# Patch-routed convolution on one core: the patch write moved to SyncE's queue, image load and store behind the reads, expert picks later, filler matmuls on TensorE

## The chip, the core and the metric

The kernel runs on one core of a Trainium2 chip. Its time is the device time of one launch, in microseconds. The kernel before takes 194.21 us (median of three runs, 193.75 to 195.1).

## What is computed

The input is a batch of 32 images of 32 channels, 32 x 32 pixels, fp32. It is normalised per image and channel, padded, and cut into 5 x 5 overlapping patches of 10 x 10 pixels per image. Each patch picks one of 8 experts from the mean of its pixels; that expert is a 3 x 3 convolution from 32 to 32 channels with bias and relu. The result is weighted with the expert's probability and added to the input.

```python
patched = patchify(x, PS)
feat = patched.mean(axis=(2, 3))
logits = feat @ Wg + bg
probs = jax.nn.softmax(logits, axis=-1)
routing = jax.nn.one_hot(jnp.argmax(logits, axis=-1), E, dtype=probs.dtype) * probs
y = conv_general_dilated(patched, w_, (1, 1), 'SAME', ...); relu(y + b_)
combined = jnp.einsum('ne,encij->ncij', routing, outs)
x = x + L0_conv(_gn(x), ...)
```

The reshapes of the reference mix patches and channels: patches are laid out as (patch, channel) in one flat order, which is why the normalised patches travel through device memory.

## The kernel before

The batch is worked off in 8 groups of 4 images (GI = 4, GROUPS = 8); 4 images by 32 channels fill the 128 partitions. One group's convolution is a **turn** of TensorE: 25 patches in 5 lots of 5 (lot 0 to lot 4). The steps of a group g:

- `load_x(g)` (L165, SyncE's queue) brings 512 KB of input into XT. The first four are issued at the start. `load_x(g + 3)` is issued in turn g, from turn 1 on.
- `statistics(g)` (VectorE, L266) waits for that load, `root(g)` (ScalarE), `deviation(g)` (VectorE, L273 to L278), `normalise(g)` and `windows(g)` (ScalarE, L423 and L434) then make WIND, the patches in SBUF. `write_windows(g)` (L455) sends WIND, 1,250 KB, to device memory, asked for on ScalarE's queue. Three buffers there take turns.
- `gate(g)` (VectorE, L282 to L296), `logits` (TensorE, L505), `routing` and `probability` (VectorE, L301 to L314, with `exponent` on ScalarE, L428), `picks` (TensorE, L511 and L513) and `selection` (VectorE, L323 and L325) yield the index of each patch's weights. ScalarE and GpSimd copy these weights into WS (L442 and L223), lot by lot.
- `read_upper(g, part)` (L175) reads the patches back from device memory into 32 partitions of XG, four DMAs for each of three parts: part 0 holds lots 0 and 1, part 1 lots 2 and 3, part 2 lot 4. `shift(g, part)` (L145), two DMAs from SBUF to SBUF, makes the two copies of them that lie one and two rows further on. It waits until the part's reads have landed; lots 0, 2 and 4 wait until the part's copies have.
- `conv` (TensorE, L523), 60 matmuls a lot, on four column groups of the array. VectorE turns each lot out of PSUM (`turn_lot`, L331). When all five are out, `weigh` (L338, L342) and `add` (L348) finish the group, and `store(g)` (L179) sends it out.

The order on each engine is written out by hand. SyncE's queue holds reads, copies, image loads and stores in one row, and an instruction there that waits holds up all behind it. In turn g SyncE asks for the reads of part 0 of g + 1 (once lot 1 of turn g is done), `load_x(g + 3)`, `store(g - 1)`, the copies of part 0 of g + 1, the reads of parts 1 and 2 (once lots 3 and 4 are done), and their copies. VectorE's row in turn g is: `routing(g + 1)`, `deviation(g + 2)`, `probability(g + 1)`, lot 4 of g - 1, `weigh(g - 1)`, `selection(g + 1)`, `add(g - 1)`, lot 0, `gate(g + 2)`, lot 1, `statistics(g + 3)`, lots 2 and 3. TensorE's turn is lot 0, `picks`, lots 1 to 4, `logits`. The picks wait for `pick_ready`, which `probability` raises.

Of the kernel before, what the change touches and what calls it, by code (L numbers as in the profile page):

```python
# [8 lines left out]
NP = NB * NB  # L9
# [32 lines left out]
LOWERS = 16 * (TAPS - 1)  # L42
FIRSTS = 16 * TAPS * GI - LOWERS
SPREAD = KEEP * KEEP


FIRST_SP = [(0, b) for b in range(GI)] + [(1, 0), (1, 1)]
# [5 lines left out]
def build(nc, x, wgs, wtab, ones, consts, out):  # L53
# [3 lines left out]
    with ExitStack() as ctx:  # L57
# [33 lines left out]
        PARTS = sb("PARTS", [128, SEG * SPREAD])  # L91

        conv_bank = [bank(f"conv_bank{i}") for i in range(NCB)]
        logit_bank, pick_bank = bank("logit_bank"), bank("pick_bank")

        windows_dram = [nc.dram_tensor(f"windows{u}", (GI * C * NP, WIN * WIN), fp32).ap() for u in range(WB)]

# [49 lines left out]
        def patches_of_image():  # L147
            return (WIND[:].rearrange("p (v h r s) -> p v h r s", v=NB, h=NB, r=WIN),
                    bass.AP(XN, 0, [[PITCH * PITCH, 128], [PS * PITCH, NB], [PS, NB], [PITCH, WIN], [1, WIN]]))

        def lay_even(e):
            return (bass.AP(WP, e * E * PAIR, [[E * E * PAIR, KP], [PAIR, E], [1, NW]]),
                    bass.AP(BLK, e * NW, [[H * W, KP], [0, E], [1, NW]]))
# [8 lines left out]
        @block.sync  # L162
        def _(sp):
            def load_x(g):
                sp.dma_start(XT[g % XB][:], x_rows[g]).then_inc(x_loaded[g % XB], 16)  # L165

            def read_upper(g, part):
                first, last = PART[part] * LOT, PART[part + 1] * LOT
                sp.wait_ge(windows_written, 16 * (g + 1))
                if g > 0:  # L170
                    sp.wait_ge(conv_done, LOTS * (g - 1) + PART[part + 1])
                for b in range(GI):
                    rows = bass.AP(XG, (b * NP + first) * PATCH, [[ROWS * KEPT, C], [PATCH, last - first], [1, PATCH]])
                    source = windows_dram[g % WB].rearrange("(b n j) w -> b j n w", b=GI, j=C)[b]
                    sp.dma_start(rows, source[:, first:last]).then_inc(upper_loaded[part], 16)  # L175

            def store(g):
                sp.wait_ge(out_ready, 2 * (g + 1))
                sp.dma_start(out_rows[g], XT[g % XB][:]).then_inc(out_stored, 16)  # L179

            def store_half(g, q):
                sp.wait_ge(out_ready, 2 * g + q + 1)
                sp.dma_start(out_rows[g][:, q * HALF:(q + 1) * HALF],
                             XT[g % XB][:, q * HALF:(q + 1) * HALF]).then_inc(out_stored, 16)

            load_x(0)
            load_x(1)
            load_x(2)
            load_x(3)
            read_first(sp, FIRST_SP)  # L190
            read_upper(0, 1)
            read_upper(0, 2)
            shift(sp, 0, 1)
            shift(sp, 0, 2)
            for g in range(GROUPS):
                if g + 1 < GROUPS:
                    read_upper(g + 1, 0)
                if g > 0 and g + 3 < GROUPS:
                    if g + 3 >= XB:
                        sp.wait_ge(out_stored, 16 * (g + 3 - XB + 1))  # L200
                    load_x(g + 3)
                if g > 0:
                    store(g - 1)
                if g + 1 < GROUPS:
                    shift(sp, g + 1, 0)
                    read_upper(g + 1, 1)
                    read_upper(g + 1, 2)
                    shift(sp, g + 1, 1)
                    shift(sp, g + 1, 2)
            for q in range(2):  # L210
                store_half(GROUPS - 1, q)
            sp.wait_ge(out_stored, 16 * (GROUPS + 1))
# [42 lines left out]
        def _(dve):  # L255
# [118 lines left out]
            selection(0)  # L374
            gate(1)
            statistics(2)

            for g in range(GROUPS):
                if g + 1 < GROUPS:
                    routing(g + 1)  # L380
                if g + 2 < GROUPS:
                    deviation(g + 2)
                if g + 1 < GROUPS:
                    probability(g + 1)
                else:
                    nc.vector.memset(SPARE[:, LOTS:LOTS + 1], 0.0).then_inc(pick_ready, 1)
                if g > 0:
                    turn_lot(g - 1, LOTS - 1)
                    weigh(g - 1)
                if g + 1 < GROUPS:  # L390
                    selection(g + 1)
                if g > 0:
                    add(g - 1)
                turn_lot(g, 0)
                if g + 2 < GROUPS:
                    gate(g + 2)
                else:
                    nc.vector.memset(SPARE[:, LOTS + GROUPS - g:LOTS + GROUPS - g + 1], 0.0).then_inc(gate_ready, 1)
                turn_lot(g, 1)
                if g + 3 < GROUPS:  # L400
                    statistics(g + 3)
                turn_lot(g, 2)
                turn_lot(g, 3)
# [6 lines left out]
        def _(act):  # L410
# [31 lines left out]
                    last = nc.scalar.copy(WS[:, at % RING, i, :], WP[:, bass.ds(index[i], PAIR)])  # L442
                last.then_inc(act_copied[lot], 1)

            def write_windows(g):
                act.wait_ge(windows_ready, g + 1)
                if g >= WB:
                    for part in range(1, SPLITS):
                        act.wait_ge(upper_loaded[part], UPPERS * (g - WB + 1))
                    if g > WB:  # L450
                        act.wait_ge(upper_loaded[0], UPPERS * (g - WB))
                    else:
                        act.wait_ge(first_loaded, FIRSTS)
                        act.wait_ge(lower_loaded[0], LOWERS)
                act.dma_start(windows_dram[g % WB].rearrange("(p k) w -> p (k w)", k=NP), WIND[:]  # L455
                              ).then_inc(windows_written, 16)

            act.dma_start(WT, wtab).then_inc(table_loaded, 16)
            act.dma_start(CONST[:], consts).then_inc(small_loaded, 16)
            act.dma_start(WGS[:], wgs.rearrange("p (m k) -> p m k", k=NP)).then_inc(small_loaded, 16)  # L460
# [6 lines left out]
            act.wait_ge(pads_set, 1)  # L467
            normalise(0)
            windows(0)
            write_windows(0)  # L470
            for e in ACT_LAYS[2:]:
                last = nc.scalar.copy(*lay_odd(e))
            last.then_inc(pairs_laid, 1)
# [4 lines left out]
            act.wait_ge(pairs_laid, 3)  # L478
            act.wait_ge(index_ready, 1)
            copies(0, 0)  # L480
            write_windows(1)
            for lot in range(1, LOTS - 1):
                copies(0, lot)
            root(2)
            for g in range(GROUPS):
                copies(g, LOTS - 1)
                if g + 1 < GROUPS:
                    exponent(g + 1)
                if g + 2 < GROUPS:
                    normalise(g + 2)  # L490
                    windows(g + 2)
                    write_windows(g + 2)
                if g + 1 < GROUPS:
                    act.wait_ge(index_ready, g + 2)
                    for lot in range(LOTS - 1):
# [6 lines left out]
        def _(pe):  # L502
# [6 lines left out]
            def picks():  # L509
                for i in range(SEG):  # L510
                    nc.tensor.matmul(pick_bank[:, i:i + 1], CONST[0:GN, C_OWN + 128 * i:C_OWN + 128 * (i + 1)],  # L511
                                     PROB[0:GN], start=True, stop=True)
                nc.tensor.matmul(pick_bank[0:1, 8:8 + INDICES], LPICK[0:GN], CONST[0:GN, C_PAIR:C_PAIR + INDICES],  # L513
                                 start=True, stop=True).then_inc(pick_done, 1)

            def conv(n):
                lot = n // LOT
# [18 lines left out]
            with nc.tensor.Fori(1, GROUPS + 1) as turn:  # L536
                for lot in range(LOTS):
# [5 lines left out]
                    for n in range(lot * LOT, (lot + 1) * LOT):  # L543
                        last = conv(n)
                    last.then_inc(conv_done, 1)
                    if lot == 0:
                        pe.wait_ge(pick_ready, turn)
                        pe.wait_ge(own_ready, turn)
                        picks()
                    if lot == LOTS - 1:  # L550
                        pe.wait_ge(gate_ready, turn)
                        logits()


def constants(bg):
# [59 lines left out]
```

## Time and profile before

| | |
|---|---|
| median of 3 runs | 194.21 us (193.75 to 195.1) |
| the profiled execution's own time | 192.22 us |
| its span, first to last instruction | 190.4 us |
| busy: TensorE matmuls, VectorE, ScalarE, GpSimd | 100.0, 120.7, 90.0, 75.0 us |
| mean granted TensorE clock | 0.866 of full speed |
| DMA | 50.93 MB, mean 267 GB/s |

No engine is busy for more than 63% of the span. A matmul's busy time is no measure of TensorE at its peak, since matmuls overlap. The time is thus read from the chain of waits and from the rows of a single turn. The profiled execution took 192.22 us, 1.8 us more than its span, and lies 2.0 us under the median of the unprofiled runs.

### The profile page before, as it was taken

The page shows a single profiled execution, that of the slowest core. Times are in us where ns is not written, and L with a number is a line of the kernel's source. Part 1 is how long each engine was busy: PE and PEld are TensorE (multiplying, and loading weights), DVE is VectorE, ACT ScalarE, POOL GpSimd, SP SyncE. Part 2 cuts the span into 40 slices and gives each one's busy share as a digit, 9 for nine tenths or more (in the row PEclk, how much of TensorE's full clock was granted, in tenths as well). Part 3 has the DMA queues.
Part 4 walks back from the last instruction along what each step waited for, and adds up shares of the span by engine and source line. Part 5 has one row for each costly group of instructions (what it writes and reads, how often), then busy time and mean ns, then how long its engine had stood idle before and what let it go on. Part 6 is the DMA issues. An engine that isn't in the chain of part 4 may idle for free.

```text
span 190.4 us, 11462 instructions
## 1 busy us (share of the span) xinstructions
PE 100.0 (53%) x4894; PEld 94.3 (50%) x4894; DVE 120.7 (63%) x271; ACT 90.0 (47%) x252; POOL 75.0 (39%) x236
## 2 busy tenths in 40 slices
PE   0003161284988612974098507862496466939740
PEld 0002061283878612974098407852486466938730
DVE  4699960293189529890889258952999229393274
ACT  2594143875485257425582368435654450760000
POOL 0760355465322446036613444245604760855000
PEclk9999999579669995799669975999589969987996
DMA  5974998248679998799979997999899889798602
GB/s 185 507 304 187 224 360 312 96 165 218 226 183 412 255 333 237 291 325 283 309 238 385 221 368 174 418 257 334 248 355 322 285 213 333 226 292 257 248 0 110
DMA packets 40545, 50.93 MB, mean 267 GB/s; under 512 B 31024, under 2 KB 33200, under 8 KB 39472
## 3 DMA queue, kind: packets, MB, share of 16 engines
q1 hardware_dynamic: 36880, 37.73, 63.3%
q10 hardware_dynamic: 3648, 13.02, 18.3%
q8 instruction: 5, 0.08, 0.2%
q14 instruction: 12, 0.10, 0.1%
HBM read 17.32 MB, written 14.43 MB: 167 GB/s over the span
## 4 chain that ended last, share of the span: by engine, by line
DMA 35%; SPq 22%; PE 21%; DVE 9%; issue 6%; ACTq 3%; ACT 3%; DVEq 0%
DMA XG<-windows 18%; PE conv_bank L523 18%; SPq L175 18%; DMA XG<-XG 15%; SPq L145 4%; DMA XT<-x 2%; PE pick_bank L511 2%; ACT WS L442 2%; ACTq L135 2%; DVE STATS L266 1%; ACTq L125 1%; DVE BLK L338 1%; DVE WP L361 1%; DVE ROWSUM L282 1%; DVE BLK L342 1%
## 5 line engine op out<-in xcount | busy, mean ns | idle before, releaser
L523 PE MATMUL conv_bank<-XG,WS 128*32 128x64 f32 x4800 | 88.1, 240 | 53.0 <-DMA XG<-XG 48.7
L523 PEld LDWEIGHTS conv_bank<-XG,WS 128*32 128x32 f32 x4800 | 82.6, 124 | 56.1 <-DMA XG<-XG 51.3
L223 POOL COPY WS<-WP 128x192 f32 x200 | 61.3, 355 | 92.9 <-issue 78.3
L442 ACT COPY WS<-WP 128x192 f32 x200 | 54.5, 348 | 68.2 <-issue 49.9
L331 DVE STREAM_TRANSPOSE YT<-conv_bank 128x320 f32<-128x320 f32 x40 | 19.5, 501 | 15.1 <-PE conv_bank L523 15.1
L266 DVE BATCH_NORM_STATS2 STATS<-XT 128x6 f32<-128x512 f32 x16 | 10.2, 680 | 24.4 <-DMA XT<-x 24.4
L338 DVE STREAM_TRANSPOSE BLK<-YT 128x1024 f32<-128x1024 f32 x8 | 17.7, 2218 | 1.1
L434 ACT COPY WIND<-XN 128x2500 f32<-128x2500 f32 x7 | 16.6, 2370 | 0.2
L505 PE MATMUL logit_bank<-GATE,CONST 128*100 128x8 f32 x40 | 5.8, 253 | 20.7 <-DVE GATE L296 20.7
L505 PEld LDWEIGHTS logit_bank<-GATE,CONST 128*100 128x100 f32 x40 | 4.9, 188 | 21.7 <-issue 15.6
L282 DVE TENSOR_REDUCE ROWSUM<-XN 128x136 f32<-128x1360 f32 x8 | 12.2, 1528 | 0.0
L511 PE MATMUL pick_bank<-PROB,CONST 100*128 100x1 f32 x36 | 7.3, 307 | 9.2 <-DVE PROB L314 9.2
L423 ACT ACTIVATE XN<-XT,NEGMR,RSTD 128x1024 f32<-128x1024 f32 x8 | 10.2, 1274 | 4.0 <-DVE NEGMR L278 3.8
L348 DVE TENSOR_TENSOR XT<-BLK,XT 128x256 f32<-128x256 f32 x32 | 11.8, 423 | 0.1
L511 PEld LDWEIGHTS pick_bank<-PROB,CONST 100*128 100x128 f32 x36 | 6.6, 259 | 10.6 <-DVE PROB L314 9.6
L342 DVE SCALAR_TENSOR_TENSOR BLK<-BLK,PBM 128x1024 f32<-128x1024 f32 x8 | 9.8, 1229 | 0.3
L243 POOL COPY WP<-BLK 128x768 f32<-128x768 f32 x8 | 6.9, 907 | 5.3 <-DMA BLK<-wtab 5.3
L273 DVE TENSOR_SCALAR NEWT<-ROOT,VAR 128x1 f32<-128x1 f32 x8 | 2.1, 267 | 7.8 <-ACT ROOT L415 7.8
L314 DVE RECIPROCAL PROB<-LSUM 100x1 f32<-100x1 f32 x8 | 1.3, 162 | 6.6 <-ACT LEXP L428 6.6
L287 DVE TENSOR_REDUCE SUMS<-ROWSUM 128x25 f32<-128x250 f32 x8 | 5.0, 629 | 0.3
L294 DVE TENSOR_TENSOR PROD<-WGS,SUMS 128x400 f32<-128x400 f32 x8 | 4.6, 575 | 0.3
L296 DVE TENSOR_REDUCE GATE<-PROD 128x16 f32<-128x400 f32 x8 | 4.6, 570 | 0.3
(37 smaller groups left out, 49.4 us busy)
## 6 DMA issues: line engine op xcount, KB each, us to landing
XG<-XG SPq DMA_DIRECT2D x30, 490.0 KB, 3.7
windows<-WIND ACTq DMA_DIRECT2D x8, 1250.0 KB, 6.7
XG<-windows SPq DMA_DIRECT2D x60, 125.0 KB, 4.0
XT<-x SPq DMA_DIRECT2D x8, 512.0 KB, 5.9
XG<-XG SPq DMA_DIRECT2D x16, 240.0 KB
out<-XT SPq DMA_DIRECT2D x7, 512.0 KB, 6.3
XG<-windows SPq DMA_DIRECT2D x32, 62.5 KB, 2.6
XG<-ones ACTq DMA_DIRECT2D x1, 1250.0 KB, 11.1
```

The lines of the kernel that those rows point to most:

```text
L175: sp.dma_start(rows, source[:, first:last]).then_inc(upper_loaded[part], 16)
L223: last = nc.gpsimd.tensor_copy(WS[:, at % RING, ACT_PAIRS + i, :], WP[:, bass.ds(index[i], PAIR)])
L266: last = nc.vector.bn_stats(STATS[:, 6 * h:6 * h + 6], XT[g % XB][:, HALF * h:HALF * (h + 1)])
L282: nc.vector.tensor_reduce(bass.AP(ROWSUM, 0, [[NB * PITCH, 128], [NB, H + 2], [1, KEEP]]), bass.AP(XN, 0, [[PITCH * PITCH, 128], [PITCH, H ...
L331: nc.vector.transpose(to, conv_bank[at % NCB][:, 0:LOT * PIX].rearrange("p (n s q) -> p n s q", s=2, q=SQ)).then_inc(bank_free[lot], 1)
L338: then_next(nc.vector.transpose(BLK[:].rearrange("p (v h s q) -> p v h s q", v=KEEP, h=KEEP, s=2), blocks))
L342: then_next(nc.vector.scalar_tensor_tensor(patches, patches, 0.0, prob, ALU.max, ALU.mult))
L348: last = nc.vector.tensor_tensor(rows, strip, rows, ALU.add)
L434: nc.scalar.copy(*patches_of_image()).then_inc(windows_ready, 1)
L442: last = nc.scalar.copy(WS[:, at % RING, i, :], WP[:, bass.ds(index[i], PAIR)])
L511: nc.tensor.matmul(pick_bank[:, i:i + 1], CONST[0:GN, C_OWN + 128 * i:C_OWN + 128 * (i + 1)], PROB[0:GN], start=True, stop=True)
L523: last = nc.tensor.matmul(o, WS[:, lot, n % LOT * 2 + b // 2, column:column + C], taps, start=kx == 0, stop=kx == TAPS - 1)
```

## The change

Five edits are made together.

1. `write_windows` for groups 2 to 7 is asked for by SyncE, right behind the four reads of part 0. ScalarE keeps those for groups 0 and 1. The waits of the function stay as they are.
2. SyncE asks for the copies of part 0 and the reads of parts 1 and 2 right behind the write. `load_x(g + 3)` and `store(g - 1)` come after these reads and ahead of the copies of parts 1 and 2.
3. The picks of a turn stand behind lot 1, no longer behind lot 0.
4. For turn 0 `routing(1)`, `probability(1)` and `deviation(2)` stand ahead of the loop, in this order, and ScalarE makes `exponent(1)` and `root(2)` behind the weight copies of lot 1, ahead of those of lots 2 and 3.
5. Behind the logits of each turn stand four matmuls with constants, 32 columns of weights by 512 of data, whose output (a bank of its own) nobody reads.

```diff
+WARM = 4
+        def write_windows(engine, g):
+            engine.wait_ge(windows_ready, g + 1)
...
+            engine.dma_start(windows_dram[g % WB].rearrange("(p k) w -> p (k w)", k=NP), WIND[:]
+                          ).then_inc(windows_written, 16)
...
             for g in range(GROUPS):
                 if g + 1 < GROUPS:
                     read_upper(g + 1, 0)
+                if g + 2 < GROUPS:
+                    write_windows(sp, g + 2)
+                if g + 1 < GROUPS:
+                    shift(sp, g + 1, 0)
+                    read_upper(g + 1, 1)
+                    read_upper(g + 1, 2)
                 if g > 0 and g + 3 < GROUPS:
...
                     store(g - 1)
                 if g + 1 < GROUPS:
-                    shift(sp, g + 1, 0)
-                    read_upper(g + 1, 1)
-                    read_upper(g + 1, 2)
                     shift(sp, g + 1, 1)
                     shift(sp, g + 1, 2)
...
             statistics(2)
+            routing(1)
+            probability(1)
+            deviation(2)
 
             for g in range(GROUPS):
-                if g + 1 < GROUPS:
+                if 0 < g and g + 1 < GROUPS:
                     routing(g + 1)
-                if g + 2 < GROUPS:
+                if 0 < g and g + 2 < GROUPS:
                     deviation(g + 2)
-                if g + 1 < GROUPS:
+                if 0 < g and g + 1 < GROUPS:
                     probability(g + 1)
...
-            write_windows(1)
-            for lot in range(1, LOTS - 1):
-                copies(0, lot)
+            write_windows(act, 1)
+            copies(0, 1)
+            exponent(1)
             root(2)
+            copies(0, 2)
+            copies(0, 3)
             for g in range(GROUPS):
                 copies(g, LOTS - 1)
-                if g + 1 < GROUPS:
+                if 0 < g and g + 1 < GROUPS:
                     exponent(g + 1)
                 if g + 2 < GROUPS:
                     normalise(g + 2)
                     windows(g + 2)
-                    write_windows(g + 2)
...
+            def warm():
+                for _ in range(WARM):
+                    nc.tensor.matmul(warm_bank[0:C, :], CONST[:, 0:C], CONST[:, 0:HALF], start=True, stop=True)
...
-                    if lot == 0:
+                    if lot == 1:
                         pe.wait_ge(pick_ready, turn)
                         pe.wait_ge(own_ready, turn)
                         picks()
                     if lot == LOTS - 1:
                         pe.wait_ge(gate_ready, turn)
                         logits()
+                        warm()
```

SyncE's queue in one steady turn of the kernel before, from the reads of part 0 to the next ones. XT<-x is the load of an image group, out<-XT a store, XG<-windows reads of patches, XG<-XG copies.

```order
L175 DMA XG<-windows 32x10x100 x4
L165 DMA XT<-x 128x1024
L179 DMA out<-XT 128x1024
L145 DMA XG<-XG 32x4x980 x2
L175 DMA XG<-windows 32x10x100 x4
L175 DMA XG<-windows 32x5x100 x4
L145 DMA XG<-XG 32x4x980 x2
L145 DMA XG<-XG 32x4x480 x2
```

The same stretch after the change (its lines have other numbers: L189 is the read, L146 the copy, L179 the load, L193 the store, L162 the write).

```order
L189 DMA XG<-windows 32x10x100 x4
L162 DMA windows<-WIND 128x2500
L146 DMA XG<-XG 32x4x980 x2
L189 DMA XG<-windows 32x10x100 x4
L189 DMA XG<-windows 32x5x100 x4
L179 DMA XT<-x 128x1024
L193 DMA out<-XT 128x1024
L146 DMA XG<-XG 32x4x980 x2
L146 DMA XG<-XG 32x4x480 x2
```

Between the reads of part 0 and the image load there stand now the write, two copies and eight reads; before, nothing.

TensorE's loop of one turn before, where 60 matmuls are a lot:

```order
L523 MATMUL conv_bank<-XG,WS 32x64 x60
L511 MATMUL pick_bank<-PROB,CONST 128x1 x2
L513 MATMUL pick_bank<-CONST,LPICK 1x57
L523 MATMUL conv_bank<-XG,WS 32x64 x240
L505 MATMUL logit_bank<-GATE,CONST 100x8 x2
```

And after:

```order
L535 MATMUL conv_bank<-XG,WS 32x64 x120
L519 MATMUL pick_bank<-PROB,CONST 128x1 x2
L521 MATMUL pick_bank<-CONST,LPICK 1x57
L535 MATMUL conv_bank<-XG,WS 32x64 x180
L513 MATMUL logit_bank<-GATE,CONST 100x8 x2
L526 MATMUL warm_bank<-CONST 32x512 x4
```

The picks stand one lot later, and the filler closes the turn.

## Rows read from the trace of the kernel before

**Rows 1.** The page's first line: span and instructions.
```profile
span 190.4 us, 11462 instructions
```
**Rows 2.** The page's chain that ended last, shares of the span by engine.
```profile
DMA 35%; SPq 22%; PE 21%; DVE 9%; issue 6%; ACTq 3%; ACT 3%; DVEq 0%
```
**Rows 3.** Timeline of TensorE: start us, length us, operation, [idle before <-releaser]; turns 3 and 4.
```profile
98.14 0.81 PE L511 MATMUL pick_bank<-PROB,CONST 100*128 100x1 f32 x4
...
98.98 1.85 PE L523 MATMUL conv_bank<-XG,WS 128*32 128x64 f32 x117
...
106.76 1.88 PE L523 MATMUL conv_bank<-XG,WS 128*32 128x64 f32 x120 [1.79 <-DMA XG<-XG]
108.57 0.52 PE L505 MATMUL logit_bank<-GATE,CONST 128*100 128x8 f32 x4
115.32 3.43 PE L523 MATMUL conv_bank<-XG,WS 128*32 128x64 f32 x120 [6.22 <-DMA XG<-XG]
```
**Rows 4.** Timeline of SyncE's queue: issue start us, time taken by the issues.
```profile
48.01 1.25 SPq L145 DMA_DIRECT2D XG<-XG  x2
...
100.95 4.73 SPq L175 DMA_DIRECT2D XG<-windows  x4
105.72 0.60 SPq L165 DMA_DIRECT2D XT<-x  x1
...
110.27 1.26 SPq L145 DMA_DIRECT2D XG<-XG  x2
111.63 6.04 SPq L175 DMA_DIRECT2D XG<-windows  x8
117.71 3.23 SPq L145 DMA_DIRECT2D XG<-XG  x4
...
160.23 2.72 SPq L175 DMA_DIRECT2D XG<-windows  x4
...
165.45 1.25 SPq L145 DMA_DIRECT2D XG<-XG  x2
```
**Rows 5.** Timeline of VectorE: the four awaited statistics at hand, and turn 3 between.
```profile
69.97 1.29 DVE L266 BATCH_NORM_STATS2 STATS<-XT 128x6 f32<-128x512 f32 x2 [5.39 <-DMA XT<-x]
...
90.96 1.29 DVE L266 BATCH_NORM_STATS2 STATS<-XT 128x6 f32<-128x512 f32 x2 [5.64 <-DMA XT<-x]
...
95.84 0.16 DVE L314 RECIPROCAL PROB<-LSUM 100x1 f32<-100x1 f32 x1 [0.41 <-ACT LEXP L428]
...
100.14 0.21 DVE L323 TENSOR_SCALAR IDX<-pick_bank 1x57 int32<-1x57 f32 x1
...
105.19 0.57 DVE L296 TENSOR_REDUCE GATE<-PROD 128x16 f32<-128x400 f32 x1
...
111.55 1.29 DVE L266 BATCH_NORM_STATS2 STATS<-XT 128x6 f32<-128x512 f32 x2 [5.36 <-DMA XT<-x]
...
132.17 1.29 DVE L266 BATCH_NORM_STATS2 STATS<-XT 128x6 f32<-128x512 f32 x2 [5.49 <-DMA XT<-x]
```
**Rows 6.** Timeline of ScalarE: the issue of the patch write, turns 0 and 3.
```profile
40.11 0.33 ACTq L455 DMA_DIRECT2D windows<-WIND  x1
...
99.42 0.34 ACTq L455 DMA_DIRECT2D windows<-WIND  x1
```
**Rows 7.** Timeline of TensorE, turn 0.
```profile
26.08 3.43 PE L523 MATMUL conv_bank<-XG,WS 128*32 128x64 f32 x120 [0.47 <-DMA XG<-windows]
36.76 1.02 PE L511 MATMUL pick_bank<-PROB,CONST 100*128 100x1 f32 x4 [7.25 <-DVE PROB L314]
```
**Rows 8.** Timeline of TensorE, the last turn.
```profile
170.12 3.33 PE L523 MATMUL conv_bank<-XG,WS 128*32 128x64 f32 x120 [3.20 <-DMA XG<-XG]
...
177.22 5.25 PE L523 MATMUL conv_bank<-XG,WS 128*32 128x64 f32 x360 [1.23 <-DMA XG<-XG]
```
**Rows 9.** Stretch: length, busy us of each engine (instructions), granted clock, DMA share, GB/s.
```profile
101.00:105.00 4.00, 3.56 (x240) 3.40 (x240) 3.93 (x8) 1.37 (x5) 1.52 (x5) 1.00 1.02 381
```
**Rows 10.** The page's DMA issues: count, KB each, median us from issue to landing.
```profile
windows<-WIND ACTq DMA_DIRECT2D x8, 1250.0 KB, 6.7
```

More of the change, by code:

```diff
@@ L93, in build @@
         conv_bank = [bank(f"conv_bank{i}") for i in range(NCB)]
-        logit_bank, pick_bank = bank("logit_bank"), bank("pick_bank")
+        logit_bank, pick_bank, warm_bank = bank("logit_bank"), bank("pick_bank"), bank("warm_bank")
         windows_dram = [nc.dram_tensor(f"windows{u}", (GI * C * NP, WIN * WIN), fp32).ap() for u in range(WB)]
@@ L149, in patches_of_image @@
                     bass.AP(XN, 0, [[PITCH * PITCH, 128], [PS * PITCH, NB], [PS, NB], [PITCH, WIN], [1, WIN]]))
+        def write_windows(engine, g):
+            engine.wait_ge(windows_ready, g + 1)
+            if g >= WB:
+                for part in range(1, SPLITS):
+                    engine.wait_ge(upper_loaded[part], UPPERS * (g - WB + 1))
+                if g > WB:
+                    engine.wait_ge(upper_loaded[0], UPPERS * (g - WB))
+                else:
+                    engine.wait_ge(first_loaded, FIRSTS)
+                    engine.wait_ge(lower_loaded[0], LOWERS)
+            engine.dma_start(windows_dram[g % WB].rearrange("(p k) w -> p (k w)", k=NP), WIND[:]
+                          ).then_inc(windows_written, 16)
         def lay_even(e):
@@ L376, in _ @@
             statistics(2)
+            routing(1)
+            probability(1)
+            deviation(2)
             for g in range(GROUPS):
-                if g + 1 < GROUPS:
+                if 0 < g and g + 1 < GROUPS:
                     routing(g + 1)
-                if g + 2 < GROUPS:
+                if 0 < g and g + 2 < GROUPS:
                     deviation(g + 2)
-                if g + 1 < GROUPS:
+                if 0 < g and g + 1 < GROUPS:
                     probability(g + 1)
-                else:
+                if g + 1 == GROUPS:
                     nc.vector.memset(SPARE[:, LOTS:LOTS + 1], 0.0).then_inc(pick_ready, 1)
@@ L443, in copies @@
                 last.then_inc(act_copied[lot], 1)
[L445 to L456, printed above, removed]
             act.dma_start(WT, wtab).then_inc(table_loaded, 16)
@@ L469, in _ @@
             windows(0)
-            write_windows(0)
+            write_windows(act, 0)
             for e in ACT_LAYS[2:]:
```

## Prediction, made before the changed kernel was run

> **What bounds the kernel now.** I read the chain that ended last first: DMA and SyncE's queue hold 57% of the span of 190.4 us, TensorE 21% [rows 1, 2]. So the order of requests decides, and not the arithmetic. Then I laid the timelines of one turn side by side. Lot 1 of turn 3 ends at 98.98 + 1.85 = 100.83, and SyncE asks for the reads of the next part 0 at 100.95 [rows 3, 4]. They have landed when the copies are asked for, at 110.27, and the copies have landed when TensorE starts the next turn at 115.32, after 6.22 us of idling. Reads 9.3 us, copies 5.05, and lot 0, the picks and lot 1 about 6.1 make a closed loop of 20.5 us. Of this the reads are the swollen term: they take 9.3 us here and 165.45 - 160.23 = 5.2 us in turn 6, where neither a patch write nor an image load runs beside them [rows 4].
>
> The second thing to see is on VectorE. The awaited statistics start at 69.97, 90.96, 111.55 and 132.17, some 20.7 us apart, each after about 5.4 us of idling for the image load asked for in the same turn [rows 5]. These 5.4 us cost nothing today. But behind the statistics stand, in VectorE's fixed row, lots 2 and 3, the routing, the picks' input, the next selection and the next gate. Call the start of such a statistics X. In turn 3 `probability` ends at X + 5.04 (95.84 + 0.16 - 90.96), selection starts at X + 9.18 and the gate ends at X + 14.8 [rows 5]. ScalarE asks for the patch write at 99.42 = X + 8.46 [rows 6].
>
> **Edits 1 and 2, the steady turns.** The gain that they could bring: the write no longer runs beside the reads of part 0, and the load and store no longer stand ahead of the copies of part 0. The reads should come down from 9.3 towards 5.2 us, up to 4.1 us a turn. The copies then stand behind the write in one queue. In the stretch where write and copies were moving together 381 GB/s were reached at a full DMA share [rows 9]; 1,250 KB at that rate are 3.4 us, half of the 6.7 us median to landing [rows 10]. Most of the gain of the reads is thus given back to the copies.
>
> More weighty is what the image load is put behind. It closes a loop of its own, from X to the next X:
> - X to the write's issue 8.46 + 0.34 [rows 6], since SyncE now waits here for WIND;
> - two copy issues 1.36 (110.27 to 111.63), eight read issues 6.04 + 0.04 [rows 4]. The reads of parts 1 and 2 also wait for lots 3 and 4. With picks at X + 5.04 to X + 5.9 and lots of 1.85 each, lot 3 ends at X + 9.6 and lot 4 at X + 11.5, so they are ready in time. If TensorE is at the lower clock level (1.2 GHz; 3.43 for a lot [rows 3]), 1.6 us later, still nearly covered;
> - issue of the load at X + 16.2, then its landing. Before it was 111.55 - 105.72 = 5.8 us [rows 4, 5], with reads, write and store about it. The nearest row from below is the copies of turn 6, 980 KB in 170.12 - 165.45 = 4.7 us with 1.25 of issue in it, so 3.4 us from the last issue [rows 4, 8]. I take 5.0: the store now stands behind it, but write, copies and reads ahead of it in the same queue, some 3,000 KB in 7.4 us, at 381 GB/s 7.9 us and more at the reads' pace.
>
> The sum is 21.2 us, against 20.7 now: +0.5 us a turn. It is passed three times, from X of group 4 to X of group 7. The ends are 19.6 (landing in 3.4) and 25.3 us: were the eight read issues paced like the four at 100.95, 1.18 us each where 0.75 is normal [rows 4], 3.5 us would come on top, and 0.6 for the slower landing. So the loop through part 0, which the edits relieve, ceases to decide, and the load loop takes its place at nearly the same length.
>
> The Trainium skill, "DMA: Bandwidth & Descriptors", section "Issuing engines are not separate DMA queues", says that transfers asked for by different engines end up on the same 16 DMA engines and interleave. By it the move of the write saves no transfer time and only settles who comes first. The full share in [rows 9] agrees.
>
> **Edit 4, and where the first X lies.** In turn 0 TensorE idles 7.25 us ahead of the picks [rows 7]. This goes: lots 0 and 1 end near 31.5 to 33 instead of 41. But the copies of part 0 of group 1 now wait on SyncE for WIND of group 2. ScalarE delivers that at 40.1 [rows 6]; its weight copies, unchanged in number, set this time. So the copies' issue comes at 40.5 instead of 48.01 [rows 4], 7.5 us earlier. From there: 1.36 + 6.0 brings 47.9, two for the reads to land, 3.3 for four copy issues, 53.2. Reads of part 0 of group 2 land after 5.2 (9.3 at worst), 58.4; copies and reads 7.4, 65.8; landing 5.0: X of group 4 at 70.8 (69 to 75), against 69.97. What turn 0 gains is eaten because the load stands 7.4 us of issues further back.
>
> **Edit 3** costs nothing on its own. In steady turns selection starts at X + 9.18 because VectorE is busy with `weigh`, and picks end by X + 5.9. Its cover is those 3 us; with it gone the gate, and so the logits, would be late. It takes 0.9 us out of the way to lot 1's end, which is no longer on the deciding loop.
>
> **Edit 5** is filler. Lots after 6.22 and after 3.20 us of idling ran at the lower level (3.43 and 3.33 us), a lot after 1.79 at the upper (1.88) [rows 3, 8]. The filler's length is bounded by a lot: 15 matmuls of 64 columns in each column group in 1.85 us, so 2,048 columns in one group take 3.95 us, and 7.3 at the lower level. Logits now follow the gate at X + 14.8, end at X + 15.3, and the filler at X + 19.3. That is later than the copies of part 0 land: write issued X + 8.8, 3.4 us for it, some 5 for the copies, X + 17.2. The filler holds lot 0 up by 2 us and gives back 1.6 by the clock. In the load loop neither counts; in the last turns both do.
>
> The page "TensorE: Matmul & The Clock Gate", its section on the idle and busy states, of the Trainium skill says that work releases the throttle and idling restores it. By it the filler should make lot 0 fast, if nothing else holds lot 0 up. The rows on lots after an idle time agree.
>
> **The last turns,** counted from X of group 7. Turn 6 starts at X + 19.3, its lot 1 ends 3.7 later, reads of part 0 land 5.2 after that (28.2), copies 4.7 (32.9); but lots 2 to 4 and the filler of turn 6 keep TensorE until about 34. Meanwhile SyncE: 28.2 + 1.36 + 6.04 + 0.6 (store) = 36.2, copies of part 1 land at 40.9, lots 2 to 4 take 5.25 [rows 8] (6.9 if slow), and from their end to the end of the span it is 190.4 - 182.5 = 7.9. That gives 54.1 to 55.7, taken 54.8. Before it is 190.4 - 132.17 = 58.2.
>
> **Sum.** 70.8 + 3 x 21.2 + 54.8 = 189.2 us of span against 190.4, a gain of 1.2 us. With 1.8 us outside the span and the 2.0 by which the median lies above the profiled execution this is 193.0 us. About 1% is what a measurement of this kernel tells from no change (its three runs spread over 0.7%), so this is within it.
>
> **Rivals.**
> - *The load loop sets the pace at about 21 us, as summed.* Chance 0.42. Its own range is a span of 186.5 to 191.5, or 190.3 to 195.3 us.
> - *Slower: SyncE's reads are held back behind the write.* The eight reads of parts 1 and 2 now queue behind 1,250 KB of write and 980 KB of copies. For it: 1.18 us per read at 100.95, when copies were queued ahead. Against it: 0.75 at 111.63, right behind 980 KB of copies [rows 4]. Its whole price is 3.5 us in each of three passes, and about as much once before X of group 4; at half of it 7 us, span 196, time 200. It decides from about 0.9 us a read upward. Chance 0.25.
> - *Faster: the load lands quickly and early.* With 3.4 us to landing, the loop is 19.6 us; X of group 4 at 69.2 and the load loop give 69.2 + 58.8 + 54.8 = 182.8; with half of it 186, time 188 to 190. For it: the reads' 5.2 in turn 6. Against it: 3,000 KB ahead in the same queue. Chance 0.21.
> - *The filler runs at the lower level.* Before the logits TensorE idles from X + 11.5 to X + 14.8, 3.3 us, and 3.20 was enough for a slow lot [rows 8]. The filler would take up to 7.3 instead of 3.95, so turns 6 and 7 start 3.4 later: span 192.6 to 196, time about 197. Against it: TensorE also waits for the picks, and lots that run slowly end later and shorten that idling. Chance 0.12.
>
> **How the numbers follow.** Of the first case about 0.17 lies over 1% below 194.2, 0.23 within 1% and 0.02 above; the faster rival adds 0.21 to the first; the last two cases give 0.08 within and 0.29 above. Faster 0.38, same 0.31, slower 0.31. The range from 188 to 200 us leaves out a tenth at either end.
>
> **What would show it.** Right: statistics of groups 5, 6 and 7 some 21 us apart, each after idle time of VectorE for the load; the load's issue at X + 16; picks that now wait for `probability`; the copies of part 0 near 40.5 in turn 0; reads of part 0 landing in 5 to 7 us; lot 0 at 1.9 us after filler that ends right ahead of it. Wrong: loads less than 4 us from issue to landing, read issues above 0.9 us each, filler of 6 us or more. The prediction falls most easily by the landing time of the load and the pace of the issues, since each counts three times.

## The result, and the profile after

The changed kernel takes 200.72 us (median of ten runs, 198.95 to 204.68) against 193.81 for the kernel before in the same number of runs. The ratio is 1.047, 95% interval 1.040 to 1.054; here and below ratios are taken over the executions within 1.5% of each kernel's fastest, since executions of one kernel scatter by a few per cent, and so they differ from the ratios of the medians. The change makes the kernel slower by 4.7%; the forecast was 193.0, no change, in a range that ends at 200. The profiled execution took 202.36 us, 1.6 us more than the median, and its span is 200.5. The times of the experiments below are medians. Beside them the kernel before took 193.67, 195.22 or 192.92 us, by the chip, so ratios compare versions better than times do.

The page of the changed kernel: the first line, DMA and TensorE clock in 40 slices, and the chain by engine and line.

```profile
span 200.5 us, 11590 instructions
...
PEclk9999999996699997579967969889985999799699
DMA  5974998488639979689893989689993989679302
...
DMA 29%; SPq 24%; PE 20%; DVE 9%; ACT 8%; issue 7%; ACTq 1%; DVEq 0%
SPq L189 19%; PE conv_bank L535 16%; DMA XT<-x 12%; DMA XG<-XG 7%; DMA windows<-WIND 7%; ACT WIND L454 4%; DMA XG<-windows 3%; DVE STATS L283 3%; PE warm_bank L526 3%; SPq L146 2%; ACT XN L443 2%; SPq L136 2%; ACT WS L462 1%; ACTq L126 1%; DVE BLK L355 1%
```

By engine the chain moved little [rows 2]: DMA holds 29% of it for 35, ScalarE 8% for 3. By line it moved more: the image load XT<-x holds 12% of it, for 2% before, and ScalarE's making of WIND and VectorE's statistics are on it. That is the load loop of the prediction. VectorE's timeline shows its period. These are the awaited statistics, with the idle time before each in brackets; they answer to [rows 5].

```profile
77.14 1.29 DVE L283 BATCH_NORM_STATS2 STATS<-XT 128x6 f32<-128x512 f32 x2 [11.70 <-DMA XT<-x]
...
99.77 1.29 DVE L283 BATCH_NORM_STATS2 STATS<-XT 128x6 f32<-128x512 f32 x2 [7.75 <-DMA XT<-x]
...
122.00 1.29 DVE L283 BATCH_NORM_STATS2 STATS<-XT 128x6 f32<-128x512 f32 x2 [7.39 <-DMA XT<-x]
...
144.75 1.29 DVE L283 BATCH_NORM_STATS2 STATS<-XT 128x6 f32<-128x512 f32 x2 [7.61 <-DMA XT<-x]
```

They lie 22.6, 22.2 and 22.8 us apart, where 20.7 was the figure before and 21.2 the forecast. The first comes at 77.1 instead of the 70.8 that was forecast. SyncE's queue over one such period, which answers to [rows 4]:

```profile
78.25 2.75 SPq L189 DMA_DIRECT2D XG<-windows  x4
85.28 0.33 SPq L162 DMA_DIRECT2D windows<-WIND  x1
85.66 2.05 SPq L146 DMA_DIRECT2D XG<-XG  x2
88.84 6.07 SPq L189 DMA_DIRECT2D XG<-windows  x8
94.96 0.60 SPq L179 DMA_DIRECT2D XT<-x  x1
95.60 0.43 SPq L193 DMA_DIRECT2D out<-XT  x1
96.07 4.32 SPq L146 DMA_DIRECT2D XG<-XG  x4
100.49 2.99 SPq L189 DMA_DIRECT2D XG<-windows  x4
```

With X = 77.14: the write is asked for at X + 8.1, the load at X + 17.8, and it lands in 99.77 - 94.96 = 4.8 us. Between the reads of part 0, issued by 81.0, and the write SyncE stands still for 4.3 us, for 4.1 of them waiting for WIND. TensorE's timeline, turns 1 to 3, answers to [rows 3]:

```profile
65.53 3.62 PE L526 MATMUL warm_bank<-CONST 128*32 128x512 f32 x8
70.43 3.56 PE L535 MATMUL conv_bank<-XG,WS 128*32 128x64 f32 x240 [1.28 <-DMA XG<-XG]
81.92 1.01 PE L519 MATMUL pick_bank<-PROB,CONST 100*128 100x1 f32 x4 [7.93 <-DVE PROB L331]
...
82.98 7.44 PE L535 MATMUL conv_bank<-XG,WS 128*32 128x64 f32 x357
91.64 0.52 PE L513 MATMUL logit_bank<-GATE,CONST 128*100 128x8 f32 x4 [1.22 <-DVE GATE L313]
```

The idle time ahead of lot 0, 6.2 us before [rows 3], is down to 1.28 in turn 2, and lots 0 and 1 run fast: 3.56 us for the two. But TensorE now idles 7.93 us ahead of the picks, for VectorE's `probability`, and what follows starts at the lower clock level: 7.44 us for three lots, which take 5.2 at the upper.

### The profile page after: what moved, and what is told of

Read it like the earlier page. It is cut to its first block, busy times and chain, and to the rows that moved or that the text cites. A ratio compares the mean times of both kernels' runs of the same rounds, so it can differ in the third digit from the quotient of the medians.

```text
span 200.5 us, 11590 instructions
## 1 busy us (share of the span) xinstructions
PE 128.3 (64%) x4958; PEld 100.6 (50%) x4958; DVE 119.9 (60%) x271; ACT 89.7 (45%) x252; POOL 76.9 (38%) x236
## 4 chain that ended last, share of the span: by engine, by line
DMA 29%; SPq 24%; PE 20%; DVE 9%; ACT 8%; issue 7%; ACTq 1%; DVEq 0%
SPq L189 19%; PE conv_bank L535 16%; DMA XT<-x 12%; DMA XG<-XG 7%; DMA windows<-WIND 7%; ACT WIND L454 4%; DMA XG<-windows 3%; DVE STATS L283 3%; PE warm_bank L526 3%; SPq L146 2%; ACT XN L443 2%; SPq L136 2%; ACT WS L462 1%; ACTq L126 1%; DVE BLK L355 1%
## 5 line engine op out<-in xcount | busy, mean ns | idle before, releaser
L240 POOL COPY WS<-WP 128x192 f32 x200 | 62.9, 361 | 103.4 <-issue 70.4
L535 PE MATMUL conv_bank<-XG,WS 128*32 128x64 f32 x4800 | 86.1, 238 | 14.9 <-issue 9.6
L535 PEld LDWEIGHTS conv_bank<-XG,WS 128*32 128x32 f32 x4800 | 82.4, 121 | 20.7 <-issue 13.8
L526 PE MATMUL warm_bank<-CONST 128*32 128x512 f32 x64 | 32.3, 653 | 0.0
L513 PE MATMUL logit_bank<-GATE,CONST 128*100 128x8 f32 x40 | 6.1, 261 | 27.8 <-DVE GATE L313 27.8
L526 PEld LDWEIGHTS warm_bank<-CONST 128*32 128x32 f32 x64 | 6.9, 118 | 18.3 <-issue 18.2
L433 ACT ACTIVATE LN<-VAR 128x1 f32<-128x1 f32 x8 | 1.6, 199 | 21.3 <-DVE VAR L286 21.2
L359 DVE SCALAR_TENSOR_TENSOR BLK<-BLK,PBM 128x1024 f32<-128x1024 f32 x8 | 10.0, 1250 | 0.3
L340 DVE TENSOR_SCALAR IDX<-pick_bank 1x57 int32<-1x57 f32 x8 | 1.6, 205 | 7.4 <-PE pick_bank L521 7.2
```

The source lines that it names most:

```text
L240: last = nc.gpsimd.tensor_copy(WS[:, at % RING, ACT_PAIRS + i, :], WP[:, bass.ds(index[i], PAIR)])
L526: nc.tensor.matmul(warm_bank[0:C, :], CONST[:, 0:C], CONST[:, 0:HALF], start=True, stop=True)
L535: last = nc.tensor.matmul(o, WS[:, lot, n % LOT * 2 + b // 2, column:column + C], taps, start=kx == 0, stop=kx == TAPS - 1)
```

## Experiments

Is it the load's place behind the eight reads, or the filler, or another edit? The first four kernels undo a single step of the change or make a single one alone.

**The load put back.** SyncE asks for the load right behind the reads of part 0; the rest stays changed.

```diff
                 if g + 1 < GROUPS:
                     read_upper(g + 1, 0)
+                if g > 0 and g + 3 < GROUPS:
...
+                    load_x(g + 3)
                 if g + 2 < GROUPS:
                     write_windows(sp, g + 2)
...
-                if g > 0 and g + 3 < GROUPS:
...
-                    load_x(g + 3)
                 if g > 0:
                     store(g - 1)
```

> The changed kernel with one step put back: SyncE asks for the image load right behind the reads of part 0, ahead of the patch write, as before; all else stays changed. Theory A (the load behind write, copies and eight reads sets the pace): the four awaited statistics, 22.2 to 22.8 us apart in the changed kernel, come 19 to 20.5 us apart, VectorE's idling for the load falls from 37.1 us in all to under 15, and the time falls by 7 us or more, to 193 or below. Theory B (filler and TensorE's stall in turn 0 cost the time): under 2 us of change, about 199 to 201.

Measured: 190.56 us, 0.981 of the kernel before (0.963 to 0.998), 10 us less than the changed kernel by the medians. VectorE's timeline of this version:

```profile
67.92 1.28 DVE L283 BATCH_NORM_STATS2 STATS<-XT 128x6 f32<-128x512 f32 x2 [2.16 <-DMA XT<-x]
...
87.72 1.29 DVE L283 BATCH_NORM_STATS2 STATS<-XT 128x6 f32<-128x512 f32 x2 [1.44 <-DMA XT<-x]
...
107.52 1.29 DVE L283 BATCH_NORM_STATS2 STATS<-XT 128x6 f32<-128x512 f32 x2 [1.27 <-DMA XT<-x]
```

They lie 19.8 us apart, and the first comes 9.2 us earlier. Theory A holds: with this one request back in its old place the whole loss is gone.

**Without the filler.** `WARM = 0` in the changed kernel.

> The changed kernel without the four filler matmuls. Theory A (load order): the statistics stay 22 to 22.8 us apart; only turn 0 (filler of 4.9 us ahead of turn 1) and the last two turns can gain, 2 to 5 us in all, time 196 to 199. Theory B (filler holds every turn up): 3 us or more of gain in each steady turn, time 190 or below. Theory C (the filler pays by the clock): slower than the changed kernel.

Measured: 198.5 us, ratio 1.042 (1.032 to 1.051). The period stays 22.6 us, as the load loop demands:

```profile
72.14 1.29 DVE L283 BATCH_NORM_STATS2 STATS<-XT 128x6 f32<-128x512 f32 x2 [11.19 <-DMA XT<-x]
...
94.78 1.29 DVE L283 BATCH_NORM_STATS2 STATS<-XT 128x6 f32<-128x512 f32 x2 [7.47 <-DMA XT<-x]
...
117.39 1.29 DVE L283 BATCH_NORM_STATS2 STATS<-XT 128x6 f32<-128x512 f32 x2 [7.49 <-DMA XT<-x]
```

The first is 5.0 us earlier than with filler. Not all of that is the filler's: lot 4 of turn 0, which ends before any filler runs, already ends 1.4 us earlier in this execution (47.95 for 49.35). From there to the end of lot 1 of turn 1 it is 6.0 us without and 9.3 us with filler, so 3.3 us are the filler's, all of them ahead of group 4's load and none in the steady turns. In the time the filler's cost is not clear of noise: the medians differ by 2.2 us, but the intervals of the two ratios overlap.

**The order alone.** The kernel before, with load and store moved behind the reads of parts 1 and 2, nothing else.

```diff
+                if g + 1 < GROUPS:
+                    shift(sp, g + 1, 0)
+                    read_upper(g + 1, 1)
+                    read_upper(g + 1, 2)
                 if g > 0 and g + 3 < GROUPS:
...
                     store(g - 1)
                 if g + 1 < GROUPS:
-                    shift(sp, g + 1, 0)
-                    read_upper(g + 1, 1)
-                    read_upper(g + 1, 2)
                     shift(sp, g + 1, 1)
```

> The kernel before with only the image load and the store moved behind the reads of parts 1 and 2; the write stays with ScalarE, no filler, picks behind lot 0. Theory A: this alone makes the kernel before slower, statistics 22 us apart or more against 20.7, time 198 to 206. Picks behind lot 0 then wait for probability ahead of lot 1, so the reads of part 0 are late too. If the load order is not the cause: 192 to 195.

Measured: 226.65 us, ratio 1.190 (1.179 to 1.201), far more than the 198 to 206 expected. The statistics lie 27.8 us apart (79.72, 107.54, 135.31, 163.28). TensorE's timeline of this version tells why:

```profile
99.86 3.43 PE L524 MATMUL conv_bank<-XG,WS 128*32 128x64 f32 x120 [4.55 <-DMA XG<-XG]
...
112.39 1.02 PE L512 MATMUL pick_bank<-PROB,CONST 100*128 100x1 f32 x4 [9.11 <-DVE PROB L315]
```

With the picks behind lot 0, lot 1 waits for `probability`, and the reads of the next part 0 wait for lot 1. The two loops are chained into one. The version with the picks put back, below, tests this.

**Early picks' input for turn 0 alone,** edit 4 made in the kernel before.

```diff
+            routing(1)
+            probability(1)
+            deviation(2)
...
-            for lot in range(1, LOTS - 1):
-                copies(0, lot)
-            root(2)
+            copies(0, 1)
+            exponent(1)
+            root(2)
+            copies(0, 2)
+            copies(0, 3)
```

> The kernel before with only the early picks' input for turn 0 (routing 1, probability 1, deviation 2 ahead of the loop, exponent and root on ScalarE earlier). The 7.25 us that TensorE idles ahead of the picks of turn 0 go; copies of part 0 of group 1, asked for at 48.0, move to 41 to 44. Expected gain 3 to 7 us, time 187 to 191, if TensorE's stall inside lot 4 of turn 0 does not grow; if it grows from 0.4 to 5 us as in the changed kernel, a gain of 0 to 3 us.

Measured: 190.98 us, ratio 0.985 (0.967 to 1.003), which includes no change. TensorE's timeline of turn 0 in this version, against [rows 7]:

```profile
29.33 0.61 PE L516 MATMUL pick_bank<-PROB,CONST 100*128 100x1 f32 x4
...
41.67 1.99 PE L528 MATMUL conv_bank<-XG,WS 128*32 128x64 f32 x127 [1.25 <-issue]
49.44 0.85 PE L528 MATMUL conv_bank<-XG,WS 128*32 128x64 f32 x19 [5.78 <-issue]
50.22 0.84 PE L510 MATMUL logit_bank<-GATE,CONST 128*100 128x8 f32 x4
```

The 7.25 us ahead of the picks are gone. In their stead a stall of 5.78 us stands in the midst of lot 4, where nothing but matmuls of the lot stand and no semaphore is waited for. In the kernel before, the idle time at this matmul is 0.4 us, but 2.69 us stand at another one, 127 matmuls ahead of it; in lots 2 to 4 of turn 0 such stalls come to 3.8 us there and to 7.7 here. The copies of part 0 of group 1 were asked for at 39.36, earlier than the 41 to 44 expected, and yet only half of the 7.25 us reaches the first awaited statistics (66.39 for 69.97), and 1.2 us the end of the span (189.2 for 190.4).

**What that stall is.** The changed kernel has it too, 4.96 us. Here SyncE in turn 0 waits until all lots are done before it asks for the write and what is behind it.

```diff
+                if g == 0:
+                    sp.wait_ge(conv_done, LOTS)
                 if g + 2 < GROUPS:
                     write_windows(sp, g + 2)
```

> The changed kernel, but in turn 0 SyncE waits until all five lots are done before it asks for the write of group 2, the copies and the reads behind it. It is to tell what TensorE's stall of 5.0 us inside lot 4 of turn 0 is, where no semaphore stands between the matmuls. Theory: the instructions of the loop's end are fetched over the same DMA engines and wait behind write and copies. Then the stall shrinks to under 2 us. If it is something on TensorE itself, it stays at 4 to 5.5 us. The whole time is no matter here.

TensorE's timeline of turn 0, first of the changed kernel, then of this version (a single run, 202.62 us):

```profile
41.55 1.99 PE L535 MATMUL conv_bank<-XG,WS 128*32 128x64 f32 x127 [2.14 <-issue]
48.50 0.85 PE L535 MATMUL conv_bank<-XG,WS 128*32 128x64 f32 x19 [4.96 <-issue]
49.28 0.84 PE L513 MATMUL logit_bank<-GATE,CONST 128*100 128x8 f32 x4
50.05 4.87 PE L526 MATMUL warm_bank<-CONST 128*32 128x512 f32 x7
```

```profile
41.91 1.99 PE L537 MATMUL conv_bank<-XG,WS 128*32 128x64 f32 x127 [2.14 <-issue]
45.57 0.53 PE L537 MATMUL conv_bank<-XG,WS 128*32 128x64 f32 x19 [1.67 <-issue]
```

The stall comes at the same matmul and shrinks from 4.96 to 1.67 us. Traffic during the stall is not what sets its length. In the changed kernel the DMA share is 0.95 in it (columns as in [rows 9]):

```profile
43.60:48.50 4.90, 0.00 (x1) 0.00 (x1) 0.64 (x2) 1.79 (x8) 1.50 (x5) 0.81 0.95 297
```

In the quiet version it is 0.00 in the 1.67 us, and in the kernel before it is 0.91 in the 0.43 us. What the matmuls wait for stands in the page's list of DMA queues:

```profile
q8 instruction: 5, 0.08, 0.2%
```

These are five packets of instructions, 0.02 MB each. The DMA view, taken in steps of 0.1 us, shows when they move. In the changed kernel the last one before the stall's end moves at 46.0, and the matmuls go on at 48.50; in the quiet version it moves at 43.2, and they go on at 45.57. In all fourteen traces the last stall of turn 0 ends 2.2 to 2.7 us after such a packet.

How long the packet takes to come follows the traffic ahead of it. From the end of the stall before, at 41.55, it is 4.5 us in the changed kernel, at a DMA share of 0.99. It is 1.3 us in the quiet version and 1.2 us in the kernel before, both at a share of 0.00. So I read the stall as a fetch of instructions that waits behind the DMA traffic; it appears only on the first pass through the loop. The fixed distance to the packet in all traces bears this out, though no run changed the fetch itself. Without any traffic a stall of 1.7 us is left. Whether the stall costs time is open: in the quiet version SyncE's queue was held back too, and the load of group 4 was asked for at 72.67, where it was 72.47.

**The picks back behind lot 0,** in the changed kernel (`if lot == 0:`).

> The changed kernel with the picks back behind lot 0. Theory A: the wait for probability (X + 5) then stands ahead of lot 1 too, so the reads of part 0 join the load loop: statistics 26 to 28 us apart instead of 22.5, time 212 to 222. If the picks' place costs nothing, as the prediction had it for edit 3: 199 to 202.

Measured: 222.58 us, ratio 1.135 (1.124 to 1.146), just above the 212 to 222 expected. The statistics lie 27.4, 27.0 and 27.4 us apart. Inside this change edit 3 is worth 17 us by the ratios and 22 us by the medians: it is what keeps the load loop and the loop through part 0 apart.

**The picks alone,** behind lot 1, in the kernel before (`if lot == 1:`).

> The kernel before with the picks behind lot 1 and nothing else. The reads of part 0 are on the loop that decides there, and the picks' 0.9 us leave it: 0.5 to 0.9 us less a turn over five turns, and in turn 0 the 7.25 us of idling ahead of the picks no longer hold lot 1 and the reads back. Time 186 to 191. By the prediction's reading (edit 3 takes 0.9 us off a way that does not decide after the change) it says nothing of before; if it is worth nothing, 193 to 196.

Measured: 188.88 us, ratio 0.985 (0.979 to 0.990), as expected. The awaited statistics start at 68.22, 1.8 us earlier than before, and lie 18.9, 20.5 and 19.4 us apart, where it was 21.0, 20.6 and 20.6 [rows 5].

**The filler alone** in the kernel before: four matmuls of 32 columns by 512 behind the logits.

> The kernel before with only the four filler matmuls behind the logits. Filler of 3.6 us fits into the 6.2 us of idling of each turn, and lot 0 should take 1.9 us instead of 3.4 where the clock holds: up to 1.5 us a turn, time 184 to 190. If what is left of idling, 2.6 to 3.3 us, still lowers the clock, as in turns 2 to 5 of the version with the load put back: 192 to 196. If it holds up turn 1 by its slow first pass: 195 to 198.

Measured: 192.79 us, ratio 0.998 (0.993 to 1.003), no change; the second of the three expectations came true. TensorE's timeline of three of its turns:

```profile
89.21 3.62 PE L554 MATMUL warm_bank<-CONST 128*32 128x512 f32 x8
95.61 3.39 PE L523 MATMUL conv_bank<-XG,WS 128*32 128x64 f32 x120 [2.78 <-DMA XG<-XG]
...
149.86 3.62 PE L554 MATMUL warm_bank<-CONST 128*32 128x512 f32 x8
154.09 1.88 PE L523 MATMUL conv_bank<-XG,WS 128*32 128x64 f32 x120 [0.61 <-DMA XG<-XG]
...
170.14 1.93 PE L523 MATMUL conv_bank<-XG,WS 128*32 128x64 f32 x120
```

The filler is as long as estimated at the upper level, 3.62 us. In turns 2 to 5 it leaves 4.41, 2.78, 2.58 and 3.52 us of idling, and lot 0 takes 3.23, 3.39, 2.97 and 2.56 us. Only in the last two turns, with 0.61 us of idling or none, does lot 0 take 1.88 and 1.93.

**The write back with ScalarE,** the load put back, filler kept.

```diff
-                if g + 2 < GROUPS:
-                    write_windows(sp, g + 2)
...
                     windows(g + 2)
+                    write_windows(act, g + 2)
```

> The kernel with the load put back, and the patch write back with ScalarE as well; filler stays. If giving the write to SyncE helps, as edit 1 means to (reads of part 0 alone on the DMA engines), this is 2 us or more slower than with SyncE's write (190.6), with reads of part 0 taking 8 to 9 us from first issue to the copies' issue. If the write's place is worth nothing: within 1.5 us of 190.6. If SyncE's wait for WIND was a cost: faster than 189.

Measured: 195.26 us, ratio 0.997 (0.988 to 1.005), against 0.981 (0.963 to 0.998) with SyncE's write. The intervals overlap, so the 1.6% rests on the traces as well. From the first read of part 0 to the copies' issue it is 8.0 to 8.8 us here in the steady turns (105.81 - 96.99 in one of them), and 5.0 to 6.7 us with SyncE's write (104.62 - 99.60 in the same one). That edit 1 relieves the reads is shown; what it is worth in time is not settled by these intervals.

**The load half way:** behind write and copies of part 0, ahead of the eight reads, filler kept.

```diff
                     shift(sp, g + 1, 0)
-                    read_upper(g + 1, 1)
-                    read_upper(g + 1, 2)
                 if g > 0 and g + 3 < GROUPS:
...
                     load_x(g + 3)
+                if g + 1 < GROUPS:
+                    read_upper(g + 1, 1)
+                    read_upper(g + 1, 2)
                 if g > 0:
                     store(g - 1)
```

The text below speaks of load and store; in the kernel that ran only the load moved, as the diff shows, and the store stayed behind the eight reads.

> The changed kernel with image load and store half way: behind the write and the copies of part 0, ahead of the eight reads. Filler stays. By the load loop, the load's issue moves from X + 17.8 to about X + 10.5, and the loop would be 15.5 us, shorter than the others; the statistics then come 19.5 to 20.5 us apart as with the load right behind the reads, the first awaited statistics 6 us or more earlier than 77.1, and the time is 189 to 194. If the write and the copies ahead of the load were the costly part, 197 or more.

Measured: 187.8 us, ratio 0.976 (0.971 to 0.982), 13 us below the changed kernel and 1 us below the range expected. The statistics of this version:

```profile
69.40 1.29 DVE L284 BATCH_NORM_STATS2 STATS<-XT 128x6 f32<-128x512 f32 x2 [6.72 <-DMA XT<-x]
...
87.99 1.29 DVE L284 BATCH_NORM_STATS2 STATS<-XT 128x6 f32<-128x512 f32 x2 [3.54 <-DMA XT<-x]
...
107.60 1.29 DVE L284 BATCH_NORM_STATS2 STATS<-XT 128x6 f32<-128x512 f32 x2 [4.28 <-DMA XT<-x]
```

They lie 18.6 and 19.6 us apart. The load is issued at 81.83, X + 12.4, and lands in 6.2 us; expected were X + 10.5 and 5. So the eight reads alone, whose issues take 6 us, were the costly thing to stand behind; write and copies were not.

**Load first, no filler, then also the store last.** Two versions after the best of both:

> The changed kernel with the image load back behind the reads of part 0, and without the filler. If the two costs add up (10 us for the load, 2.2 us for the filler by the medians, 5 us of it in turns 0 and 1 by the traces), 184 to 188.5 us, the fastest so far. If the filler's clock pays where the load no longer decides, 190 or more.

> The load behind the reads of part 0, no filler, and the store behind the copies of parts 1 and 2, so that these copies don't queue behind 512 KB. In the version without filler TensorE still idles 1.2 to 1.6 us for the copies of parts 1 and 2 in the last turns. Expected 0 to 2 us below the 187.9 of that version, 184 to 188; slower than 188 would mean that the store at the turn's end now runs beside the reads of part 0, which decide again.

Load first without filler: 187.91 us (183.67 to 192.05), against 195.22 for the kernel before beside it. With the store behind the copies of parts 1 and 2 as well: 186.02 us, ratio 0.969 (0.964 to 0.974), 3.1% under the kernel before. This is the lowest median, and the version beats both kernels. That the store's place has a part in it is not shown: both versions lie 3.6 to 3.7% under the medians of the kernel before beside them, and the interval overlaps that of the load half way. In the traces TensorE's idling ahead of lot 2 in the last two turns falls from 1.23 and 1.59 us to none and 0.18, but that ahead of lot 0 in the last turn grows from 3.36 to 4.27.

The cut shows the second version against the changed kernel; the lines that went from the old places are left out.

```diff
-WARM = 4
+WARM = 0
...
                     read_upper(g + 1, 0)
+                if g > 0 and g + 3 < GROUPS:
...
+                    load_x(g + 3)
...
                     shift(sp, g + 1, 1)
                     shift(sp, g + 1, 2)
+                if g > 0:
+                    store(g - 1)
```

## Why the prediction was wrong

The forecast span was 70.8 + 3 x 21.2 + 54.8 = 189.2. Measured it is 77.1 + 67.6 + 55.75 = 200.5. Of these 11.3 us the medians show 7.7 (200.72 for 193.0). The rest is that the prediction took the median to lie 2.0 us above the profiled execution's time, as before, and now it lies 1.6 us below it.

**The mechanism of the steady turns was right.** The load loop took the place of the loop through part 0. Picks waited for `probability`, and lot 0 ran fast after the filler. The reads of part 0 came down, for group 2 from 8.9 us to 4.9 between the first read and the issue of the copies. The copies of part 0 in turn 0 were issued at 40.66 where 40.5 stood, and the load landed in 4.5 to 5.0 us where 5.0 stood. The last turns were 1 us off.

**Term 1, X of group 4, 6.3 us too low.** The step that failed is the one under edit 4: "1.36 + 6.0 brings 47.9 ... 53.2", which ran SyncE's queue through turn 0 as if TensorE were never late. SyncE's queue in turn 0 of the changed kernel, and TensorE's lots 0 and 1 of turn 1:

```profile
40.66 2.04 SPq L146 DMA_DIRECT2D XG<-XG  x2
42.80 9.15 SPq L189 DMA_DIRECT2D XG<-windows  x8
52.00 3.44 SPq L146 DMA_DIRECT2D XG<-XG  x4
58.82 2.59 SPq L189 DMA_DIRECT2D XG<-windows  x4
```

```profile
55.18 3.51 PE L535 MATMUL conv_bank<-XG,WS 128*32 128x64 f32 x234
```

The reads of part 2 waited for lot 4, which ended at 49.35 by the stall, so the queue was through at 55.4 where 53.2 stood. The next reads of part 0 then waited 3.4 us more for lot 1 of turn 1. That one ended at 58.7, since the first filler lay ahead of it, 5.3 us long from 50.05 on at the changing clock. So the reads came at 58.82, 5.6 us late; the last 0.7 us came behind them. The version without filler had the reads at 54.09 and its first statistics at 72.14. By these two traces 3.3 of the 6.3 us are the filler's, which the prediction priced only for steady and last turns. The other 3.0 us arise in turn 0 in the main, where the stall stood (4.14 us in the version without filler). Its price, 5 us for 0.4, was in no term and no rival; how much of the 3.0 us it is no run shows.

**Term 2, the load loop, 1.3 us too short, three times.** The write's issue came at X + 8.1 to 8.4 where 8.46 stood, and the landing held. The load's issue was at X + 17.8 in each of the three periods, where X + 16.2 stood. The first period has its rows above: two copy issues took 2.05 us behind the write, for 1.26, and then SyncE waited 1.1 us for lot 3. In the second there was no wait for a lot:

```profile
108.29 2.27 SPq L146 DMA_DIRECT2D XG<-XG  x2
110.66 6.82 SPq L189 DMA_DIRECT2D XG<-windows  x8
```

Here the issues themselves were slower, 2.27 for 1.26 us and 6.82 for 6.04; of the eight reads the first two took 1.3 and 1.4 us, the others 0.6 to 0.7. The third period is like the second (2.05 and 6.79). The prediction called the lateness of lot 3 "still nearly covered", with 1.6 us for it. Its own rows give more: two lots lie between the picks and the end of lot 3, and at 3.43 us for 1.85 each they end 3.2 us later.

**The rivals.** The time landed where the slower rival stood (200), but that is luck. The rival priced 3.5 us a pass. What came of it was about half of that, 1.8 us in the second period and 1.5 in the third (0.8 for the copies in the first), and the larger miss lay in turn 0. Its sign, reads above 0.9 us each, did not show either: they were issued in 0.76 to 0.85 us each. The filler rival did not come: in steady turns the eight filler records took between 3.6 and 5.3 us, and they cost little, since the load loop decided there. The faster rival needed a landing of 3.4 us.

**Edit 3** was said to cost nothing on its own. That was true and missed its weight: without it the change loses another 17 to 22 us, and by itself it makes the kernel before 1.5% faster. The trace of before held the reason: the reads of part 0 wait for lot 1, and the picks with their wait stood ahead of lot 1.

## What to carry to other kernels

- A request moved back in a queue costs nothing only while its own loop, from the request to what it feeds and back to the next request, is shorter than the one that decides. Sum that loop, wait by wait, before moving it: here idle time of 5.4 us looked like cover, and eight issues of 0.75 us used it up.
- Put a wait behind the last instruction that others wait for. The same wait behind lot 1 or ahead of it differed by 17 to 22 us in the changed kernel, and by 1.5% in the kernel before.
- Price an added instruction in the first pass of a loop apart from the steady pass. By the traces the filler cost 3.3 us in turn 1, where there was no idling to fill, and nothing in the steady turns.

## What the runs showed of the hardware

- TensorE's first pass through its loop stalls between matmuls without any semaphore, at a few fixed places 127 or 128 matmuls apart. In all fourteen traces the last such stall ends 2.2 to 2.7 us after a packet of instructions (0.02 MB, queue q8) has moved. The stall inside lot 4 is 3.0 to 5.8 us in the versions that have write and copies in flight when the packet is due. It is 1.67 with the queue held quiet, 1.67 and 1.49 in the versions with the order alone and the filler alone, and 0.43 in the kernel before, where the DMA share ahead of the packet was 0.00.
- After 3.62 us of filler at the upper clock level, lot 0 took 3.39 us behind 2.78 us of idling, 2.56 behind 3.52 and 1.88 behind 0.61. In the changed kernel lots 0 and 1 took 3.56 us for the two behind 1.28 us of idling.
- Issues right behind a large write are slower: two copy issues took 2.05 to 2.27 us behind 1,250 KB, 1.26 without it, and two reads behind them took 1.3 and 1.4 us instead of 0.6.
